# A three-engine attention and expert kernel: the misc pieces ahead of the products in ten gaps, and the stack transfers in another order over two queues

## What was changed

The clusters stay as they are. In ten of twelve gaps TensorE now issues the misc piece ahead of the products (in gaps 7 and 10 behind them). The rows of maxima of half 0 leave SyncE's queue for ScalarE's, in gaps 9 and 10; the writes and spreads of the reciprocals go the other way; half 1's rows of maxima come right behind half 1's stack. The last of the three parts of the maxima is computed by GpSimd instead of VectorE. The input's transpose moves from gap 7 to 6, the expert's second matrix from 6 to 7, the first rope projection from 10 to 9, the output projection from 9 to 10, with what feeds and follows them. Variances are taken one step earlier, right behind their statistics.

The diff, cut where it repeats itself:

```diff
@@ -101,7 +101,7 @@
         return [k for what, k in cluster(c) if what == kind]
 
 
-    GROUP_GAP = {1: (0, 0), 2: (0, 1), 3: (0, 2), 4: (0, 3), 5: (0, 4),
+    GROUP_GAP = {1: (0, 0), 2: (0, 1), 3: (0, 2), 4: (0, 3), 
                  6: (1, 0), 8: (1, 1), 9: (1, 2), 10: (1, 3), 11: (1, 4)}
     GROUP_OPS = [1, 2, 2, 2, 1]
     N_MASK = 2 * 2 * sum(GROUP_OPS)
...
...
@@ -288,6 +289,12 @@
         def max_buf(k):
             return ring_ps[(2 * k + 1) % 3]
 
+        def m_rows(half, par, part, r):
+
+            col = half * HALF_COLS + 2 * S * r
+            return (q_stack[par][M_ROW + part:128:ROW_GROUP, col:col + 2 * S].rearrange("g (a q) -> g a q", q=KB),
+                    m_parts[32 * r:32 * r + 32, half, part, :])
+
 
         tokens_ps = [ring_ps[0][:, BANK * half:BANK * half + BANK] for half in range(2)]
         attn_ps = ring_ps[1][:, 0:BANK]
@@ -332,13 +339,13 @@
                     sp.dma_start(parts_view((q_parts_dram, k_parts_dram)[qk], half),
                                  parts[64 * half:64 * half + 64, qk, :, :]).then_inc(parts_written[qk][half], 16)
 
-            def load_stack(b, off, half, par, last_use, qk):
+            def load_stack(b, off, half, par, last_use, qk, groups=(0, 1)):
 
                 if later(last_use):
                     sp.wait_ge(scores_done, last_use)
                 sp.wait_ge(parts_written[qk][half], at(16, b, off, 15))
                 cols = slice(half * HALF_COLS, (half + 1) * HALF_COLS)
-                for g in range(2):
+                for g in groups:
                     src = (q_parts_dram, k_parts_dram)[qk][half, 0:3 * DH, g * HALF_COLS:(g + 1) * HALF_COLS]\
                         .rearrange("(c d) n -> d c n", c=3)
                     for q_part, row, n in RUNS:
@@ -350,14 +357,11 @@
                         else:
                             sp.dma_start(k_stack[par][to, cols], src[:, 0:n, :]).then_inc(stack_loaded[half], 16)
 
-            def load_m_rows(b, off, half, par):
-                sp.wait_ge(m_split, at(8, b, off, 4 * half + 3))
+            def load_m_rows(b, half, par):
+                sp.wait_ge(m_last, at(2, b, 0, half))
                 for part in range(3):
                     for r in range(2):
-                        col = half * HALF_COLS + 2 * S * r
-                        sp.dma_start(q_stack[par][M_ROW + part:128:ROW_GROUP, col:col + 2 * S]
-                                     .rearrange("g (a q) -> g a q", q=KB), m_parts[32 * r:32 * r + 32, half, part, :])\
-                          .then_inc(m_rows_loaded[half], 16)
+                        sp.dma_start(*m_rows(half, par, part, r)).then_inc(m_rows_loaded[half], 16)
 
             def gather(b, off):
 
@@ -366,6 +370,18 @@
                 heads = pv_dram.rearrange("(h e d) n -> h e d n", e=2, d=DH)
                 sp.dma_start(recip[:, :], heads[:, 1, 0, :]).then_inc(gathered, 16)
                 sp.dma_start(numer[:, :], heads[:, 0, :, :]).then_inc(gathered, 16)
+
+            def write_recips(b):
+                heads = pv_dram.rearrange("(h e d) n -> h e d n", e=2, d=DH)
+                sp.wait_ge(recip_done, at(1, b, -1, 0))
+                sp.dma_start(heads[:, 1, 0, :], recip[:, :]).then_inc(recip_written, 16)
+
+            def spread_recips(b):
+                heads = pv_dram.rearrange("(h e d) n -> h e d n", e=2, d=DH)
+                sp.wait_ge(recip_written, at(16, b, -1, 15))
+                if later(v := at(1, b, -2, 0)):
+                    sp.wait_ge(attn_done, v)
+                sp.dma_start(denom[:, :], heads[:, 1, 0:1, :].to_broadcast([16, DH, S])).then_inc(recip_spread, 16)
 
             def load_experts(b, par):
 
@@ -392,25 +408,28 @@
                 if has(1):
                     for qk in range(2):
                         load_stack(b, 1, 1, 1 - par, at(SLOTS, b, -1, 17), qk)
+                if has(0):
+                    load_m_rows(b, 1, par)
                 if has(-1) and b != B:
                     gather(b, -1)
-                if has(0):
-                    load_m_rows(b, 0, 1, par)
-                if has(2):
-                    write_parts(b, 0)
-                    load_stack(b, 2, 0, par, at(SLOTS, b, 0, 8), 0)
-                    write_parts(b, 1)
                 if has(0):
                     if later(v := at(1, b, -1, 0)):
                         sp.wait_ge(residual_done, v)
                     sp.dma_start(x_res[:, :, :], x_v[row(b, 0), :, :, :]).then_inc(res_loaded, 16)
+                if has(2):
+                    write_parts(b, 0)
+                if has(-1) and b != B:
+                    write_recips(b)
                 if has(4):
                     sp.wait_ge(xnT_ps_done, at(1, b, 3, 0))
                     sp.dma_start(x_in[:, :, :], x_v[row(b, 4), :, :, :]).then_inc(x_loaded, 16)
+                if has(-1) and b != B:
+                    spread_recips(b)
                 if has(2):
+                    load_stack(b, 2, 0, par, at(SLOTS, b, 0, 8), 0, (0,))
+                    write_parts(b, 1)
+                    load_stack(b, 2, 0, par, at(SLOTS, b, 0, 8), 0, (1,))
                     load_stack(b, 2, 0, par, at(SLOTS, b, 0, 8), 1)
-                if has(1):
-                    load_m_rows(b, 1, 0, 1 - par)
                 if has(-1):
                     sp.wait_ge(out_done, at(1, b, -1, 0))
                     sp.dma_start(out_v[row(b, -1), :, :, :], out_sb[:, :, :]).then_inc(stored, 16)
@@ -477,6 +496,11 @@
                 pool.wait_ge(var_done, at(1, b, 3, 0))
                 pool.tensor_tensor(rstd[:, :], var_eps[:, :], minus_half[:, :], ALU.pow).then_inc(rstd_done, 1)
 
+            def last_of_max(b, off, half):
+                pool.wait_ge(m_split, at(6, b, off, 3 * half + 2))
+                pool.tensor_tensor(m_parts[:, half, 2, :], m_rest[:, half, :], m_parts[:, half, 1, :], ALU.subtract)\
+                    .then_inc(m_last, 1)
+
             def rest_of_w1(b):
                 pool.wait_ge(w1_hi_done, at(1, b, 2, 0))
                 pool.tensor_tensor(w1_lo[:, :], w1_sb[:, :], w1_hi[:, :], ALU.subtract).then_inc(w1_lo_done, 1)
@@ -507,30 +531,36 @@
 
             def step(b, par, has):
                 for c in range(GAPS):
+                    if c == 0 and has(3):
+                        deviations(b)
                     if c == 0 and has(-1):
                         residual(b, par)
+                    if c == 2 and has(0):
+                        last_of_max(b, 0, 1)
+                    if c == 5 and has(2):
+                        if b != -2:
+                            rotate(b, 1)
+                        last_part(b, 0)
+                    if c == 6 and has(2) and b != -2:
+                        rest(b, 1)
+                    if c == 6 and has(0):
+                        mask_group(b, 0, 4)
+                    if c == 7 and has(2) and b != -2:
+                        last_part(b, 1)
+                    if c in GROUP_GAP and has(0):
+                        mask_group(b, *GROUP_GAP[c])
                     if c == 1 and has(2):
                         rotate(b, 0)
-                    if c == 5 and has(2) and b != -2:
-                        rotate(b, 1)
-                    if c == 5 and has(3):
-                        deviations(b)
-                    if c == 6 and has(2):
-                        if b != -2:
-                            rest(b, 1)
-                        last_part(b, 0)
-                        if b != -2:
-                            last_part(b, 1)
-                    if c in GROUP_GAP and has(0):
-                        mask_group(b, *GROUP_GAP[c])
                     if c == 3 and has(2):
                         rest(b, 0)
-                    if c == 6 and has(2):
+                    if c == 7 and has(3):
+                        rest_of_xnT(b, par)
+                    if c == 7 and has(2):
                         rest_of_w1(b)
-                    if c == 8 and has(-1) and b != B:
+                    if c == 8 and has(1):
+                        last_of_max(b, 1, 0)
+                    if c == 9 and has(-1) and b != B:
                         normalise(b)
-                    if c == 9 and has(3):
-                        rest_of_xnT(b, par)
                     if c == 7 and b == -3:
                         fill_pads()
 
...
@@ -602,6 +619,13 @@
                 nc.scalar.activation(xnT[1 - par][:, :], misc_ps[:, :], ACT.Identity, accum_out=x_sum[:, :])\
                   .then_inc(xnT_done, 1)
 
+            def load_m_rows(b, par, parts_of):
+
+                act.wait_ge(m_last, at(2, b, 1, 0))
+                for part in parts_of:
+                    for r in range(2):
+                        nc.scalar.dma_start(*m_rows(0, 1 - par, part, r)).then_inc(m_rows_loaded[0], 16)
+
             def part(b, qk, i):
                 src = rope_a if i == 0 else rope_b
                 act.wait_ge(rotated if i == 0 else rest_done, at(2, b, 2, qk))
@@ -613,21 +637,21 @@
 
```

(152 more changed lines are left out.)

## The program it belongs to

```python
xn = layernorm(x)                                  # x: (16, 512, 128) f32
q, k, v = heads(xn @ w_qkv)                        # (16, 16, 512, 8)
q, k = rope(q), rope(k)
p = softmax(where(causal, q @ k.T * 8 ** -0.5, min))
attn = merge(p @ v) @ w_out
e = argmax(xn.mean(1) @ Wr + br)                   # one expert a sequence
ffn = relu(xn @ W1[e] + b1[e]) @ W2[e] + b2[e]     # 128 -> 512 -> 128
out = x + attn + ffn
```

## Baseline

| | |
|---|---|
| median of 3 executions | 734.0 us (732.59 to 736.41) |
| the profiled execution | 735.49 us, span 733.3 us |
| mean granted TensorE clock | 0.921 |
| TensorE busy | 602.3 us (82%) |
| VectorE busy | 536.7 us (73%) |
| ScalarE busy | 421.2 us (57%) |
| GpSimd busy | 416.2 us (57%) |
| DMA moved | 79.83 MB, 90022 packets |

### Its profile

How to read it: one execution, slowest core, us unless ns; L and a number is a source line. 1 busy time by engine, 2 the same in 40 slices (tenths; PEclk the granted TensorE clock), 3 DMA queues, 4 the chain that set the end, 5 groups by cost and what they waited for, 6 DMA issues and landing times. The chain is left out here.

```text
span 733.3 us, 23369 instructions
## 1 busy us (share of the span) xinstructions
PE 602.3 (82%) x9068; PEld 338.1 (46%) x9068; DVE 536.7 (73%) x1077; ACT 421.2 (57%) x546; POOL 416.2 (57%) x697
## 2 busy tenths in 40 slices
PE   2377797969799797979889797979979797969875
PEld 1235353535446363635545363644636363634523
DVE  4369796959778696968878696978878696767701
ACT  1212574747567474756657474756657574746671
POOL 4414374747647374756748374765747474753453
PEclk9658799999989999999999899999999999997997
DMA  2333334253444425343444425244443525343120
GB/s 84 99 110 90 90 83 131 79 144 95 132 124 120 128 78 153 94 136 111 145 123 110 140 72 151 91 144 114 138 126 98 144 83 137 92 128 97 46 64 29
DMA packets 90022, 79.83 MB, mean 109 GB/s; under 512 B 26158, under 2 KB 73774, under 8 KB 89902
## 3 DMA queue, kind: packets, MB, share of 16 engines
q1 hardware_dynamic: 81274, 66.06, 33.2%
q10 hardware_dynamic: 8640, 12.29, 4.8%
HBM read 52.40 MB, written 25.13 MB: 106 GB/s over the span
## 5 line engine op out<-in xcount | busy, mean ns | idle before, releaser
L963 DVE TENSOR_REDUCE block_max<-ring_ps 128x16 f32<-128x1024 f32 x288 | 341.1, 1214 | 69.6 <-PE ring_ps L726 68.6
L552 ACT ACTIVATE probs<-ring_ps 128x1024 f32<-128x1024 f32 x288 | 284.0, 1023 | 186.0 <-PE ring_ps L689 184.8
L462 POOL TENSOR_SCALAR_AFFINE_SELECT probs<-probs 64x256 f32<-64x256 f32 x512 | 203.7, 414 | 135.0 <-ACT probs L552 112.6
L689 PE MATMUL ring_ps<-q_stack,k_stack 51*64 51x512 bf16 (+7 forms) x2048 | 123.5, 305 | 73.4 <-DMA q_stack<-m_parts 51.1
L751 PE MATMUL pv_ps<-probs,v_pad 128*32 128x512 f32 (+7 forms) x2048 | 170.9, 444 | 1.4 <-POOL probs L462 0.8
L726 PE MATMUL ring_ps<-k_stack,q_stack 48*64 48x512 bf16 (+7 forms) x2048 | 119.8, 297 | 0.0
L495 POOL TENSOR_TENSOR rope_a<-rope_a,rope_b 128x512 f32<-128x512 f32 x31 | 39.7, 1279 | 135.3 <-DVE rope_b L1002 133.4
L689 PEld LDWEIGHTS ring_ps<-q_stack,k_stack 51*64 51x64 bf16 x2048 | 50.8, 109 | 122.2 <-issue 114.0
L751 PEld LDWEIGHTS pv_ps<-probs,v_pad 128*32 128x32 f32 x2048 | 53.1, 114 | 85.5 <-issue 75.6
L585 ACT ACTIVATE hT<-misc_ps,b_sb 128x512 f32<-128x512 f32 x64 | 44.0, 687 | 62.4 <-PE misc_ps L789 61.1
L717 PE MATMUL ring_ps<-mask 64*64 64x128 bf16 (+1 forms) x1152 | 69.5, 228 | 4.0 <-issue 3.2
(11 more groups left out here) (79 smaller groups left out, 645.2 us busy)
## 6 DMA issues: line engine op xcount, KB each, us to landing
w_sb<-in_L_ffn_W_dram SPq DMA_DIRECT2D x32, 256.0 KB, 2.8
pv_dram<-pv_sb ACTq DMA_DIRECT2D x30, 256.0 KB, 2.7
q_parts_dram<-parts SPq DMA_DIRECT2D x32, 192.0 KB, 2.8
q_stack<-q_parts_dram SPq DMA_DIRECT2D x64, 96.0 KB
k_parts_dram<-parts SPq DMA_DIRECT2D x32, 192.0 KB, 3.5
k_stack<-k_parts_dram SPq DMA_DIRECT2D x64, 96.0 KB
x_in<-in_L_attn_x_dram SPq DMA_DIRECT2D x16, 256.0 KB, 4.2
q_stack<-q_parts_dram SPq DMA_DIRECT2D x64, 64.0 KB
```

The source lines that it names most:

```text
L462: pool.affine_select(out=view, in_=view, compare_op=ALU.is_ge, fill=0.0, base=0, pattern=[[0, view.shape[1]], [1, KB]], channel_multiplier ...
L552: nc.scalar.activation(probs[:, k % 9, :], scores_buf(k)[:, :], ACT.Exp, scale=SCALE)\
L689: last = nc.tensor.matmul(scores_buf(k)[64 * r:64 * r + 64, BANK * g + col:BANK * g + col + S - KB * j], k_stack[par][heads, c + KB * j:c ...
L963: nc.vector.tensor_reduce(block_max[:, k // 9, k % 9, :], max_buf(k)[:, :].rearrange("q (a c) -> q a c", c=KB), AX.X, ALU.max).then_inc(bl ...
```

## Timing with the edit

The edit saved 10.6% of the run time.

| | before | after |
|---|---|---|
| median | 734.2 us | 656.45 us (653.54 to 659.35) |
| ratio, 95% interval | | 0.8939 (0.8892 to 0.8986) |
| the profiled execution | 735.49 us, span 733.3 us | 657.14 us, span 655.1 us |
| TensorE busy | 602.3 us | 573.4 us |
| TensorE idle (span less busy) | 131.0 us | 81.7 us |

What follows compares the result with a forecast made beforehand. TensorE was taken to bound the steady rows except at their ends, where it waits for rows of maxima. At best 80 us gained (51, some 9, about 20), 18 taken back: 734 - 80 + 18 = 672 us, range 655 to 697.

Steps and rivals of the forecast that it cites:

- The wait: At row ends, TensorE's wait for the rows of maxima nearly goes: worth 51 us, plus some 9 us of issue waits.
- The means: Half 0's six transfers, issued from ScalarE in gaps 9 and 10 instead of SyncE, land at 366 to 367 us.
- The clock: Behind the hole at row ends, half of 3 us of half-clock TensorE work in 15 rows is saved, about 20 us.
- What gives back: ScalarE's added issues, GpSimd's subtraction, SyncE's reciprocal transfers and block maxima holding TensorE in some gaps cost 18 us.
- The moved pieces: In the gaps, pieces moved ahead of the products change order, not work; counted zero.

## Afterwards

### Why the prediction held, and where its sum was off

The forecast was 672 us with a range of 655 to 697; measured were 656.45 us, only 1.5 us inside its lower end, and one execution of four (653.5 us) lay below it. The main cause is the one forecast: at the end of each row TensorE stood idle for the rows of maxima, which lay ready for 8 us (356.7 to 364.6 us in the row read) while SyncE worked through its queue, and then ran at half clock. With only those six transfers moved to ScalarE the kernel took 683.1 us, 50 us of the 78; the wait for them fell from 51.1 to 4.8 us.

The forecast added three terms, 60 us for the wait, 20 for the clock and 18 that come back. The profiled spans give 67.6 + 28.9 - 18.3 = 78.2 us for the same three.

- **The wait (51 us and some 9 us read as issue).** Right. All idle time ahead of the second pass's scores fell from 73.4 to 5.8 us; 6.2 of these 67.6 us are shorter waits for block maxima (11.0 to 4.8). What held SyncE was read loosely: between 356.7 and 364.6 us it issued stacks, the write of k's parts and two input loads; the expert loads named beside the stacks begin only at 369.8.
- **The means (ScalarE's queue).** Named too narrowly. With the transfers put back on SyncE, but in SyncE's new order, the kernel took 661.6 us. The change removes the late issue twice: it moves the transfers, and it brings the stack loads ahead, whose k part was issued by 406.1 us in a row that TensorE ended at 407.1, and is issued 5 us ahead of the next scores now (326.1 against 331.2 us). The Trainium skill, "Trainium Kernel Development and Optimization", section Key Constraints, says that transfers issued from several engines run on the same 16 DMA engines, and that spreading them saves only the sequencers' issue time. The runs agree: where the queue is free in time, its owner makes no difference that the intervals show.
- **The clock (20 us).** The mechanism is right and was measured alone, the size too small. A filler that kept all four quarters of the array at work through the hole left the transfers late and brought 713.5 us, 18 us less than before, with 26.6 us less busy time on the kernel's own work. In the full change TensorE's busy time fell by 28.9 us. An estimate of what the clock withheld, from the mean granted clocks, is (1 - 0.921) x 733.3 = 57.9 us before and (1 - 0.958) x 655.1 = 27.5 us after; these 30.4 us are some 10 more than the 20 forecast. The 3 us at half clock were read from one row; in three of fifteen (from 202.5, 410.7 and 659.5 us) 0.50 held for six us or more. The Trainium skill, "TensorE: Matmul & The Clock Gate", section "HAM oscillation — how this bites in real kernels", describes this pattern: a wait for a DMA in every tile, and behind it matmuls at half rate. The trace agrees, with TensorE idle from 366 to 369 us and 0.50 until about 372.
- **What gives back (18 us).** The sum came out near by luck: idle time fell by 67.6 us ahead of the scores and by 49.3 in all, so 18.3 us came back, but not where they were forecast. Block maxima were to hold TensorE, and they did so where only the transfers moved (19.0 us of waits), but in the full change they cost 4.8 us. The time came back at the input's transpose (idle ahead of it 16.9 to 24.5 us) and ahead of the first pass's mask (4.0 to 12.1 us), most of that in wait for exponentials.
- **The moved pieces, counted zero.** This is the step that failed. With the misc pieces (one piece of other work in each gap) put behind the products in all gaps again, the rest of the change left in, the kernel took 669.8 us, 13 us more and within 3 us of the forecast. The sum fits that kernel, whose three terms are 65.0, 18.4 and 19.2 us, and not the one that was changed. Part of the cause shows in waits: ScalarE, whose queue is in order, waits 72.7 us for those products instead of 34.7, and TensorE 20.0 instead of 8.0 for the exponentials behind. But 8.3 us come back at the transpose, idle time grows by 3.5 us in all, and the other 10.5 us are longer busy time, of which the lower clock explains some 3. The rest stays open.

Of the 78 us, the late transfers account for 50 with what hangs on them, and the order of misc and products for about 13, measured the other way round. The remaining 15 or so were not isolated. The earlier k stack is a candidate: 6.3 us of waits for it, and 1.6 us read as issue at the same scores, are in the kernel with ScalarE's transfers alone and not in the full change. VectorE's shorter busy time is not one by itself: cut by 30 us on top of those transfers, with the variances taken one step earlier, it gave 689.8 us against 683.1.

### What to carry to other kernels

Where an engine waits for a transfer whose data lay ready long before, read the issuing queue's timeline and ask what stood ahead of it; the gain is the wait plus the half-clock work behind it, so price both. When work is moved among in-order queues, look for each consumer that stands at the head of its queue with critical work behind it: that can decide whether the order of two pieces is free, and whether time saved on an engine reaches anybody.

### What the runs showed of the hardware

The granted clock behind two fillers that kept TensorE busy for some 3 us each differed. Fourteen matmuls (64 columns of weights) back to back on one quarter of the array, put into fourteen of the holes, ended with the clock at 0.50 in nine and left it at 1.00 in five (729.8 us); in four of the nine TensorE had been idle for only 0.29 us ahead of them. With all four quarters at work in holes of the same place it stayed at 1.00 behind all fourteen (713.5 us). The busy time of the profile doesn't tell these two apart. The fillers differ in the quarters at work and so in the matmuls in flight at once, and no run tells which of it counts.

VectorE's normalising operations had a median of 1175 ns before and 342 ns after (the middle of the run). One row before the change, VectorE first and GpSimd second:

```profile
389.91 3.05 DVE L1066 TENSOR_SCALAR x_in<-x_in,mean_var,rstd 128x128 f32<-128x128 f32 x4
```
```profile
388.97 1.16 POOL L500 TENSOR_TENSOR rope_b<-rope_a,parts 128x512 f32<-128x512 f32 x1 [0.26 <-ACT parts L611]
390.09 2.43 POOL L505 TENSOR_TENSOR parts<-rope_b,parts 128x512 bf16<-128x512 f32 x2
```

The four took 336, 1182, 1328 and 440 ns. The two long ones lie beside GpSimd's pair of subtractions and end with them, at about 391.4 and 392.6 us; the last one begins at 392.5, as they end. One row after the change:

```profile
307.45 1.20 DVE L1097 TENSOR_SCALAR x_in<-x_in,mean_var,rstd 128x128 f32<-128x128 f32 x4
```
```profile
306.54 1.16 POOL L524 TENSOR_TENSOR rope_b<-rope_a,parts 128x512 f32<-128x512 f32 x1
308.10 1.75 POOL L481 TENSOR_SCALAR_AFFINE_SELECT probs<-probs 64x256 f32<-64x256 f32 x4 [0.40 <-ACT probs L582]
```

The four took 335 to 430 ns here, beside the last 0.25 us of a subtraction and the begin of a mask (the affine select). The Trainium skill, "SBUF — State Buffer", section "Who interferes with whom", has VectorE and GpSimd share a pair of ports, which an instruction of VectorE in a two-port mode (one that `tensor_scalar` can enter) or GpSimd's, whichever comes first, holds for its whole length while the other engine is blocked. The trace agrees for the subtractions: 1.2 to 1.3 us with one beside the whole instruction, 0.34 us as a median after the move. The move saved VectorE 30 us; in the kernel with ScalarE's transfers alone it saved no time of the kernel.
